# A graph-attention and mixing kernel: a division spread over two engines, paced gathers, a one-hot moved

**Profiler page.** The page is one execution under the profiler, slowest core; times in us unless marked ns, Lnnn a source line. Parts: engine busy times, 40 slices in busy tenths (PEclk is TensorE's granted clock), DMA queues, the critical chain, the costliest instruction groups (busy, mean ns, idle before and its releaser), DMA issues.

```text
span 1116.6 us, 14947 instructions
## 1 busy us (share of the span) xinstructions
PE 953.8 (85%) x5195; PEld 824.1 (74%) x5195; DVE 788.7 (71%) x1394; ACT 508.3 (46%) x1016; POOL 376.6 (34%) x408
## 2 busy tenths in 40 slices
PE   0998788888889888778655589999999999999996
PEld 0776677777678777667444378899887989898996
DVE  6787669888888988988988845675555555555553
ACT  1200143444444344344331246656645666766663
POOL 0043777777766767666665000000000000000000
PEclk9998889999998989998787679999999999999999
DMA  7332444444444444344475000000000000000012
GB/s 219 105 107 65 134 138 122 139 133 131 120 128 123 117 126 131 105 129 126 112 234 154 30 29 1 1 1 1 29 1 29 1 29 1 29 1 1 1 38 78
DMA packets 51371, 89.34 MB, mean 80 GB/s; under 512 B 10454, under 2 KB 34346, under 8 KB 51277
## 3 DMA queue, kind: packets, MB, share of 16 engines
q0 software_dynamic: 18768, 52.88, 17.3%
q1 hardware_dynamic: 32509, 35.27, 10.1%
HBM read 81.42 MB, written 6.68 MB: 79 GB/s over the span
## 4 chain that ended last, share of the span: by engine, by line
PE 45%; DVE 35%; issue 8%; ACT 7%; POOL 2%; DMA 1%; DVEq 1%; ACTq 0%; SPq 0%; POOLq 0%
PE bank L888 12%; PE bank L889 12%; PE bank L890 12%; DVE G L1218 8%; DVE U L1326 8%; ACT junk L506 4%; PE bank L698 2%; DVE sums L1224 2%; PE bank L727 2%; DVE oh L1206 2%; POOL G L444 2%; DVE bank L1327 2%; DVE U L1323 2%; DVE ksum L1322 1%; PE bank L955 1%
## 5 line engine op out<-in xcount | busy, mean ns | idle before, releaser
L444 POOL DMA_INDIRECT G<-projected_rows,src_l x391 | 373.2, 954 | 230.4 <-issue 113.7
L1489 DVE TENSOR_TENSOR hil<-hid,hil 128x1024 fp32r<-128x1024 f32 (+2 forms) x112 | 122.0, 1089 | 201.9 <-ACT hil L639 201.9
L631 ACT ACTIVATE hid<-bank,faff 128x512 f32<-128x512 f32 (+2 forms) x224 | 158.9, 723 | 151.8 <-PE bank L890 149.7
L768 PE MATMUL bank<-G,oh 128*128 128x264 f32 x782 | 193.2, 406 | 38.1 <-DVE G L1218 37.2
L768 PEld LDWEIGHTS bank<-G,oh 128*128 128x128 f32 x782 | 155.1, 201 | 71.9 <-DVE G L1218 44.2
L888 PE MATMUL bank<-ew,hil 128*128 128x256 f32 (+1 forms) x400 | 113.5, 284 | 1.5 <-DVE feat_rows L1501 1.4
L889 PE MATMUL bank<-ew,hil 128*128 128x256 f32 (+1 forms) x400 | 113.0, 283 | 0.0
L890 PE MATMUL bank<-ew,hil 128*128 128x256 f32 (+1 forms) x400 | 113.0, 282 | 0.0
L639 ACT CAST hil<-hid 128x1024 fp32r<-128x1024 f32 (+2 forms) x112 | 105.3, 940 | 9.8 <-ACT hid L631 0.4
L1218 DVE TENSOR_TENSOR G<-G,bank 128x3072 f32<-128x3072 f32 (+1 forms) x33 | 109.1, 3306 | 0.0
L888 PE MATMUL bank<-frh,ew 128*128 128x512 f32 (+2 forms) x224 | 85.5, 382 | 9.9 <-DVE frl L1465 9.9
(11 more groups left out here) (292 smaller groups left out, 1654.5 us busy)
## 6 DMA issues: line engine op xcount, KB each, us to landing
dstb<-targets SPq DMA_DIRECT2D x32, 384.0 KB, 3.7
G<-projected_rows,src_l POOLq DMA_INDIRECT x391, 2.8
projected_rows<-sums SPq DMA_DIRECT2D x25, 132.0 KB, 2.6
x_in<-in_x SPq DMA_DIRECT2D x3, 1024.0 KB, 8.6
U<-in_x SPq DMA_DIRECT2D x24, 128.0 KB, 4.1
out<-feat_rows SPq DMA_DIRECT2D x24, 128.0 KB
TT<-in_W SPq DMA_DIRECT2D x8, 256.0 KB, 3.0
wqkv<-in_W SPq DMA_DIRECT2D x8, 256.0 KB, 3.0
```

Source lines behind the costliest of these rows:

```text
L444: g.indirect_dma_start(out=G[slot][:, c, :], out_offset=None, in_=table[:, :], in_offset=bass.IndirectOffsetOnAxis(ap=src_l[:, grp, c:c + ...
L631: A.activation(hid[layer][:, m, 0:cols], bank[2 * layer + m][:, 0:cols], ACT.Relu, bias=faff[:, 2 * layer + 1, j:j + 1], scale=faff[:, 2 * ...
L768: ins = T.matmul(b_seg[g % 2][:, 0:ROW], oh[g % 2][:, c, :], G[g % SLOTS][:, c, :], start=(c == 0), stop=(c == ch - 1))
L1489: V.tensor_tensor(hidl[layer][par][:, :, 0:cols], hid[layer][:, :, 0:cols], hidh[layer][par][:, :, 0:cols].bitcast(F32), ALU.subtract).the ...
```

**Timings so far.**

| | value |
|---|---|
| time, median of 3 runs | 1116.46 us (1116.16 to 1116.91) |
| the profiled execution | 1118.57 us, span 1116.6 us |
| TensorE busy | 953.8 us, 85% |
| VectorE busy | 788.7 us, 71% |
| ScalarE busy | 508.3 us, 46% |
| GpSimd busy | 376.6 us, 34%, all of it in the first 620 us |
| an indirect gather, issue to landing (median) | 2.8 us |

**Task.**

```python
# graph attention
e = leaky_relu(h_src[src] + h_trg[trg])
exp_e = exp(e - max(e))
denom = segment_sum(exp_e, trg)
out = segment_sum(h_prime[src] * exp_e / (denom[trg] + 1e-10), trg)

# mixer, on sequences of length 1: t2 holds q, k, v of each head (32 wide)
q, k = relu(q), relu(k)
vk = einsum('ngdl,ngel->ngde', v, k)
out = einsum('ngde,ngdl->ngdl', vk, q)          # v * sum(k) * q
out = out / (sum(v, -1) + ATT_EPS)              # one element: v / (v + eps)
```

**Change tried.** It does four things. The reciprocal of v + eps on VectorE is replaced: ScalarE computes |v + eps|, from it y = exp(-ln|v + eps|), and sign(v + eps); VectorE multiplies v by the sign, improves y by one Newton step, y * (|v + eps| * y - 2), and multiplies the parts, with the sign of the result turned by a factor of -1. `mix` is cut in two, and `ratio` is its second part. The one-hot of a group is built by `targets_of`, between `mix` and `ratio` of the round before, no longer at the head of `messages`. The two register loads of a window become one instruction with two values. Each gather waits until the gather three back has landed; for that each slot has three semaphores, and `scores` waits for all three.

```diff
+WAYS = 3
-        gath = [sem(f"gath{i}") for i in range(SLOTS)]
+        gath = [[sem(f"gath{i}_{j}") for j in range(WAYS)] for i in range(SLOTS)]
+        def landed(grp, way):
+            return 16 * sum(len(range(way, CHUNKS[i], WAYS)) for i in range(grp % SLOTS, grp + 1, SLOTS))
...
             def gather(grp):
...
+                    if c < WAYS and grp:
+                        pool.wait_ge(gath[(grp - 1) % SLOTS][c], landed(grp - 1, c))
+                    elif c >= WAYS:
+                        pool.wait_ge(gath[slot][c % WAYS], landed(grp - SLOTS, c % WAYS) + 16 * (c // WAYS))
                     g.indirect_dma_start(
...
-                    ).then_inc(gath[slot], 16)
+                    ).then_inc(gath[slot][c % WAYS], 16)
...
             def epsilon(t):
-                A.activation(vbuf[t % 2], b_v[:, :], ACT.Identity, bias=e[:, 1:2]).then_inc(s["eps_ready"], 1)
+                chain.link(A.activation(vbuf[t % 2], b_v[:, :], ACT.Abs, bias=e[:, 1:2]))
+                chain.link(A.activation(b_k[:, :], vbuf[t % 2], ACT.Ln))
+                A.activation(b_k[:, :], b_k[:, :], ACT.Exp, scale=-1.0)
+                act.wait_ge(s["qk_ready"], t + 1)
+                A.activation(kbuf[t % 2], b_v[:, :], ACT.Sign, bias=e[:, 1:2]).then_inc(s["eps_ready"], 1)
...
             def load_window(g):
-                tile_of[g] = dve.value_load(tab[0:1, g:g + 1, 0], min_val=0, max_val=NT - 1)
-                more_of[g] = dve.value_load(tab[0:1, g:g + 1, 1], min_val=0, max_val=NPAD // P)
+                _, values = nc.values_load_multi_w_load_instructions(tab[0:1, g, :], engines=[mybir.EngineType.DVE], min_val=0, max_val=NT - 1,
+                                                                          skip_runtime_bounds_check_because="targets are node numbers")
+                tile_of[g], more_of[g] = values
...
             def scores(g):
-                dve.wait_ge(gath[g % SLOTS], sum(16 * CHUNKS[i] for i in range(g % SLOTS, g + 1, SLOTS)))
+                for way in range(WAYS):
+                    dve.wait_ge(gath[g % SLOTS][way], landed(g, way))
...
-            def messages(g):
+            def targets_of(g):
                 ch, par = CHUNKS[g], g % 2
                 dve.wait_ge(s["exp_done"], g + 1)
                 onehot(oh[par][:, 0:ch, :], key[:, g, 0:ch], par, ch)
+            def messages(g):
+                ch, par = CHUNKS[g], g % 2
...
+            def ratio(t):
+                par = t % 2
+                y = b_k[:, :]
                 dve.wait_ge(s["eps_ready"], t + 1)
-                link(V.reciprocal(vbuf[par], vbuf[par]))
+                link(V.tensor_tensor(b_v[:, :], b_v[:, :], kbuf[par], ALU.mult))
+                link(V.tensor_tensor(vbuf[par], vbuf[par], y, ALU.mult))
+                link(V.scalar_tensor_tensor(out=vbuf[par], in0=vbuf[par], scalar=-2.0, in1=y, op0=ALU.add, op1=ALU.mult))
                 link(V.tensor_tensor(b_v[:, :], vbuf[par], b_v[:, :], ALU.mult))
-                V.tensor_tensor(qbuf[par], qbuf[par], b_v[:, :], ALU.mult).then_inc(s["o_ready"], 1)
+                V.scalar_tensor_tensor(out=qbuf[par], in0=b_v[:, :], scalar=-1.0, in1=qbuf[par], op0=ALU.mult, op1=ALU.mult).then_inc(s["o_ready"], 1)
...
                 if 0 <= t < NT:
                     mix(t)
+                if g + 1 < NG:
+                    targets_of(g + 1)
+                if 0 <= t < NT:
+                    ratio(t)
```

More of the change, by code:

```diff
@@ L1294, in _ @@
             V.memset(lneps[:, :], math.log(ATT_EPS / ATANH_MAX))
+            targets_of(0)
             messages(0)
@@ L1311, in _ @@
             window(2)
+            targets_of(1)
             A2 = ATANH_MAX ** 2
```

**After the run.** The edit cost 0.96% of the run time.

| | before | after |
|---|---|---|
| time, median | 1117.17 us (1115.51 to 1119.14, 10 runs) | 1127.45 us (1122.38 to 1135.01, 10 runs) |
| ratio to before | | 1.0096, interval 1.0072 to 1.0119 |
| the profiled execution | 1118.57 us, span 1116.6 us | 1124.63 us, span 1122.8 us |
| VectorE busy | 788.7 us | 759.0 us |
| ScalarE busy | 508.3 us | 550.8 us |

The kernel became slower by about 1%, and its times spread wider: 12.6 us from the lowest to the highest, against 3.6 us before.

A forecast was written before the change was run, and what follows sets the result against it. The prediction took VectorE to set the pace in 25 of 33 groups, at 16.28 us a round, with GpSimd the next limit. It summed 1116.5 - 21 - 3 + 2, rounded up a little, to 1095 us, range 1084 to 1111.

The forecast's parts named there:

- The loop on VectorE: In the 25 groups with a mix tile, VectorE's 16.28 us loop would lose about 0.8 to 0.9 us per tile, 21 us.
- The five operations: 128x512 operations on VectorE replacing the reciprocal and two products (4.76 us), at about 0.70 us each, 3.5 us in all.
- the wait for ScalarE behind the one-hot: VectorE's one-hot (1.75 us) would cover most of ScalarE's three added activations (2.1 us), leaving about 0.35 us of waiting.
- The dropped register load: In groups with a tile, half a microsecond saved ahead of the window's first operation is waited out for ScalarE's squares.
- the six groups behind the last tile: There the dropped register load may give 0.6 us each, some 3 us.
- the next limit: GpSimd's twelve gathers take 12 x (0.95 + 0.31) = 15.1 us, against a new loop of 15.4 us.
- The new waits: Gathers land in 2.8 us, three back is 3.8 us: waits nearly always met; late landings and VectorE's waits cost 2 us.
- The way to the other side: Landings later than 3.8 us slow gathers from 1.26 to 1.45 us, groups take 17.4 us, about 1147 us; slower 0.09.

**Why the prediction was wrong.**

The main cause of the outcome: each gather waits until the gather three back has landed, and landings are late often enough that GpSimd, not VectorE, sets the pace of most of the loop: from 300 to 440 us the chain of waits of the changed kernel has only gathers, their landings and their issue in it. With these waits alone taken out of the changed kernel it took 1090.07 us and not 1127.45 us; with them alone put into the old kernel it took 1131.85 us and not 1117.62 us. Everything else in the change is worth 27.6 us (1117.62 to 1090.07), and the waits cost 37.4 us on top of it, more than all of it. The old kernel lost only 14 us by them. There GpSimd still had time to spare in the middle of the loop, 26.8 us of waiting for TensorE's sums between 220 and 520 us, and its trace shows no loss there.

- **The loop on VectorE would lose 0.8 to 0.9 us a tile, 21 us in all.** Right, a little low: without the waits on landings the rounds from messages(0) to messages(28) took 433.4 us against 459.3 before, 25.9 us less. In the timelines, from the start of relu(q) times the sum of k to the start of the scaled rows of the next group it took 7.24 us before (345.62 to 352.86) and 6.20 us after (315.01 to 321.21): 1.04 us less, the one-hot within both stretches. The five operations took 0.69 to 0.70 us each, and the wait for ScalarE behind the one-hot was 0.18 us, where 0.35 was expected, so most of what the estimate missed is that wait. The Trainium skill says in "VectorE: DVE Perf Modes", section "Walkthrough: the 8-slice pipeline in each mode", that the reciprocal is an iterative divide run with a repeat count of 8. The trace agrees that it is far more than one pass: 3.35 us, against 0.70 us for a product of the same 128x512.
- **The dropped register load gives nothing while a tile is in the loop.** Right, to the tenth. The issue time ahead of the window's first operation fell from 1.26 to 0.53 us (22.6 and 9.6 us in 18), and the wait for ScalarE's squares grew from 0.74 to 1.47 us (13.3 and 26.5 us in 18).
- **It gives some 3 us in the six groups behind the last tile.** Too high: without the waits on landings it took 62.2 us from messages(27) to messages(32), against 64.1 before, 1.9 us. Only four of these six groups have a window to load, as the last window is loaded two rounds before the last.
- **GpSimd is the next limit, at 15.1 us for a group.** Right in size: without the waits a group of gathers starts every 15.18 us. VectorE's rounds are then 15.2 us apart as well, shorter than the 15.4 that was forecast, so the two limits meet.
- **The new waits would nearly always be met, and cost 2 us with those on VectorE.** This is the step that failed: they cost 37.4 us. It set a median of 2.8 us against 3 x 1.25 = 3.75 us and allowed for only a few late landings. In a chain of 388 waits the tail counts: of the 144 gathers from 220 to 520 us whose landing the trace of the changed kernel has, 19 landed after 3.8 us or more, and in that stretch GpSimd was idle up to a landing 32 times, 28.5 us in all, of which about 19 us are beyond the usual gap of 0.30 us. Also the 3.75 us were not always there. In one stall read closely the gather waited for had started at 310.82 us and landed at 315.04; without a wait the next one would have started at 314.77, 0.27 us before that landing. It started at 315.78, 1.01 us late, because about 0.7 us more went by between the landing and its start. That is so at the gathers that have a second wait ahead of them, as the sixth of each group has; at the others it was 0.2 to 0.3 us.
- **The way to the other side that the prediction named was this one,** with landings later than 3.8 us; it put 1.45 us on every gather and 1147 us on the whole. The mechanism was right and the size was not: a gather took 16.31/12 = 1.36 us on average, which is just the pace of the old loop, so the middle gained nothing, and the rounds from messages(28) to messages(32) lost 10.3 us. Slower was given a chance of 0.09.

What makes a gather late is mostly the load of a group's targets, 384 KB from SyncE's queue, repeated to 128 partitions. It starts when the scores are done, and since GpSimd and VectorE go round in step it meets the same gather in each group: in 17 of the 18 groups from 3 to 20 of the changed kernel a landing ended an idle time of 0.5 to 2.2 us ahead of the fifth or sixth gather, most often the sixth. With this load cut to one partition, which leaves stale targets for the scores, the kernel took 1102.06 us, 25 of the 37 us, and in only 2 of these 18 groups did such a landing still hold up one of the two gathers. The Trainium skill says in "DMA: Bandwidth & Descriptors", section "SWDGE vs HWDGE vs iDMA", that software and hardware queues feed different internal queues of one DMA engine, and that the engine goes round between them. The trace agrees so far as it can show it: both queues moved packets in the 4.3 us from the start of that gather to its landing, 140 of the gathers and 144 of the load, and the gather beside the load landed after 4.22 us against a median of 2.8. In the last groups loads of rows of x and of expert weights come on top, and landings reach 7.4 us. What delays the remaining late landings (4.9 us with the small load) stays open; it was not tried.

In the old kernel gathers landed as late as 4.2 us too between 220 and 520 us, against the same median of 2.8, but nobody in that stretch was held up by any one of them: the last gather of group 14 started at 311.64 us, and VectorE came to that group's scores at 324.50. A wait on each landing makes the lateness of any one gather the loss of the engine that has the least time to spare.

**What to carry to other kernels.**

A wait that bounds how many transfers are in flight must be sized by the latest landings under the loads that run beside them, and not by the median: here a wait for the landing three back cost 37 us and one for the landing four back cost nothing that could be measured (1088.67 us, against 1090.07 us without such waits). Before such a wait is put on an engine, look at how much idle time that engine has in a round; GpSimd had 1.2 us of 16.3, and the rest of the change was taking even that away. Where such a wait stands beside another one ahead of the same instruction, count a longer restart for it, here 0.7 to 0.8 us against 0.2 to 0.3. And read a change that bundles several parts part by part: a gain of 27.6 us was in there, hidden by a wait that had no part in it.

**What the runs showed of the hardware that was not expected.**

- When a gather's wait is already met, it adds nothing: the gap between two gathers is 0.30 us with and without it. When it is not met, the time from the landing to the start of the gather depends on whether a second wait stands ahead of the same gather. The first, the sixth and in most groups the tenth gather have one. In the four traces with these waits, where they give the landing, 27 stalls (idle time above the usual gap) at such gathers took 0.7 to 0.8 us from landing to start, as in two stalls in a row (315.08 to 315.78 and 332.28 to 332.99, both at the sixth gather), and 67 stalls at gathers with the one wait alone took 0.2 to 0.3 us. The tenth gathers of groups 29 to 31, which have no second wait, are among the 67. These rows of the changed kernel's chain of waits, 345 to 360 us, show a stall of the second kind, at a seventh gather (start us, us, what):

```profile
345.49 5.16 DMA G<-projected_rows,src_l
350.65 0.26 issue
350.91 0.94 POOL G L453
```

- So a wait for the landing three back leaves different room. The same lateness cost one gather and not another in the changed kernel. In group 22 the third gather, of 443.07 us, landed after 3.5 us, and the sixth started at 447.34, 0.52 us late; in group 13 the first gather, of 292.08 us, landed after 3.5 us as well, and the fourth, which has no second wait, started at 295.83, not late at all. An estimate from this: three gathers of 1.25 us leave a landing 3.75 - 0.70 = 3.05 us at the sixth gather before it costs anything, and about 3.5 us at one with a single wait. Another estimate: with 16 of the 18 groups stalled at the sixth gather and 0.5 us more in each, the second wait is behind some 8 of the 37 us; no kernel without it was run.
- One gather more in flight (5.0 us and not 3.75 from start to start) took GpSimd's idle time up to a landing in 220 to 520 us from 28.5 us in 32 gaps to 3.2 us in 7.
- In 220 to 520 us gathers of the changed kernel land after 2.7 to 5.2 us, and up to 4.9 us even with the load of targets cut to 3 KB.
